# Three moves in an attention and feed-forward kernel: the last turn of y two steps later, taps and a turn of x forward in the filling, the last sums' adds on GpSimd

## The chip, the cores and the metric

The kernel runs on one core of one Trainium2 chip. The time is device microseconds from launch to end, as the median of several executions. One execution was also taken by the hardware profiler; all times within the program below are microseconds from the first instruction of that execution.

## What is computed

The input x has 4 sequences of 512 tokens with 256 numbers each. One layer of gated slot attention is followed by a feed-forward layer with int8 weights, each with a residual sum and a layer norm. Cut to what matters:

```python
h = x                                              # [4, 512, 256]
q, k, v, w = (silu(conv4(h @ W)) for W in (Wq, Wk, Wv, Ww))   # 16 heads of 128, causal 4-tap filter per channel
g = log_sigmoid(h @ Wf1 @ Wf2); beta = sigmoid(h @ Wb); w = l2norm(w)
# scan over 512 steps: two 128x128 states per head, decayed by exp(g), written with beta * w
# s = q @ Sk * SCALE; a = softmax(s); o = a @ Sv
o = rms_norm(o) * norm_w * sigmoid(h @ Wg1 @ Wg2 + bg2)
y = layernorm(x + o.reshape(4, 512, 2048) @ Wo)
fused = silu((y @ w_gate) * s_gate) * ((y @ w_up) * s_up)      # 256 -> 1024
out = layernorm(y + (fused @ w_down) * s_down)                 # 1024 -> 256
```

## The kernel before

The program is written by hand, one instruction stream per engine, and semaphores tie the streams together; the order on each engine is the order of the code. No planner moves anything.

**Attention.** The work is cut into 64 units, 16 heads times 4 sequences, in slots (`slots`): in slot n the unit u1 is projected and convolved, u2 (one slot older) has its scores, u3 its mix, u4 its output. Slots 0 and 1 fill this pipeline, and they also load and turn the input. `turn_x(pe, b)` transposes sequence b of x on TensorE into both banks of `mix_ps`; `high_x` (ScalarE) and `low_x` (VectorE) split it into `hT_hi` and `hT_lo`. `first_products`, `first_copies`, `first_lows` do the same for the two first products of the gates (`f1`, `g1`), and `beta_products`, `beta_flip`, `beta_rows` make beta, in the same banks. In a slot each of w, q, k (index i = 0, 1, 2) is projected by `project(u, i)` (six matmuls of 512 columns), started by `tap(act, u, i)` on ScalarE and finished by three `conv_tap(dve, u, i, k)` on VectorE; `tanh` and `silu_qk` (GpSimd) finish q and k. `grow_U` (a copy and two products, line 567 and 584) grows the keys' factors level by level on VectorE.

**Feed-forward.** 32 steps i, 8 for each sequence b = i // 8. Step i has `gate_and_up(i)` on TensorE, a tanh on ScalarE (line 1287), two fused products on VectorE (lines 1421 and 1426: `gate_mid`, `fused`), the split of `fused` into a high part (ScalarE, line 1281) and a low part (GpSimd, line 1118), and `down(i)`, which TensorE runs two steps later. Between the steps stand the norms of the sequences. For the next sequence's input `turn_y(pe, b)` transposes y into two banks, and `highs(act, b)` and `lows(dve, b)` split it. The table `TURN_AT` says after which step that happens. For sequence 3 it uses the banks `tr_ps` and `V_ps`, in which sequence 0's down products are summed, and so it waits until `residual(dve, 0, c)` has read them, which VectorE does in steps 9 and 10:

```python
            wait(pe, ffn["yT_lo"], b * KT)
            if b == 3:
                pe.wait_ge(ffn["res"], C)
```

The four residuals of a sequence are each a scaled copy out of PSUM (line 483) and an add of y (line 485); `final_stats` takes the statistics, GpSimd raises the variance to -0.5 (`final_rstd`, line 516), `final_norm` (line 505) normalizes, and SyncE stores. In the loop of VectorE `final_norm(0)` follows step 13. After step 31 the order on VectorE is `final_norm(2)`, the residuals of sequence 3, `final_stats(3)`, `final_norm(3)`. TensorE's `gate_and_up(i)` waits until `fused` of step i - 2 is done.

Of the kernel before, what the change touches and what calls it, by code (L numbers as in the profile page):

```python
# [61 lines left out]
def build(nc, x, Wq, Wk, Wv, Ww, cq, ck, cv, Wf1, Wf2, Wb, Wg1, Wg2, bg2, norm_w, Wo,  # L62
# [14 lines left out]
    with ExitStack() as ctx:  # L77
# [364 lines left out]
        TURN_AT = {3: 1, 6: 2, 11: 3}  # L442
# [35 lines left out]

        def residual(dve, b, c):

            dve.wait_ge(ffn["down_ps"], (b + 1) * FT)
            a = acc[:, b * C + c, :]
            nc.vector.scalar_tensor_tensor(a, down_ps(b, c), 0.5, sd_sb[:, :], ALU.mult, ALU.mult).then_inc(ffn["scaled"], 1)
            dve.wait_ge(ffn["scaled"], b * C + c + 1)
            nc.vector.tensor_tensor(a, a, y[:, b * C + c, :], ALU.add).then_inc(ffn["res"], 1)

        def final_stats(dve, b):

            dve.wait_ge(ffn["res"], b * C + C)
# [530 lines left out]
        def _(pool):  # L1020
# [107 lines left out]
        def _(act):  # L1128
# [7 lines left out]
            for s in slots(H, B):  # L1136
# [40 lines left out]
                for r in range(LEVELS):  # L1177
# [16 lines left out]
                    if s.n == 1 and r == 1:  # L1194
                        first_copies(act, 2)
                        beta_exp(act, 2)
                    if u1 and r == 1:
                        if s.n == 0:
                            act.wait_ge(cq_in, 16)
# [12 lines left out]
                    if s.n == 0 and r == 2:  # L1212
                        high_x(act, 1)
# [27 lines left out]
                    if u1 and r == 5:  # L1241
                        if s.n == 0:
                            act.wait_ge(ck_in, 16)
# [56 lines left out]
        def _(dve):  # L1300
# [7 lines left out]
            for s in slots(H, B):  # L1308
# [25 lines left out]
                for r in range(1, LEVELS):  # L1334
# [16 lines left out]
                    if s.n == 0 and r == 2:  # L1351
                        dve.wait_ge(cq_in, 16)
                        dve.wait_ge(ck_in, 16)
                    if s.n == 1 and r == 2:
# [3 lines left out]
                    if s.n == 0 and r == 3:  # L1358
                        low_x(dve, 1)
# [12 lines left out]
                    if u1 and r in (6, 7):  # L1372
# [26 lines left out]
                    if u1 and r == 8:  # L1399
# [17 lines left out]
            for i in range(STEPS):  # L1417
# [33 lines left out]
        def _(pe):  # L1451
# [35 lines left out]
            for s in slots(H, B):  # L1487
# [54 lines left out]
                for r in range(LEVELS):  # L1542
# [46 lines left out]
                    if s.n < 2 and r == 1:  # L1589
                        turn_x(pe, (1, 3)[s.n])  # L1590
# [84 lines left out]
```

## Time and profile before

| what | value |
|---|---|
| median of 3 runs | 1989.41 us (1987.39 to 1990.56) |
| the profiled execution | 1987.3 us, span 1985.6 us |
| TensorE matmul busy | 1921.0 us, 97% |
| VectorE, ScalarE, GpSimd busy | 1774.2, 1395.3, 1333.7 us |
| chain of waits, by engine | TensorE 85%, GpSimd 7%, VectorE 4% |
| granted TensorE clock, mean | 0.987 of full speed |

The time is that of the whole execution; the span runs from the first to the last instruction. Busy shares are means over stages with different limits: the filling (the first 90 us or so), the steady slots of the attention, and the feed-forward stage (from about 1870 us) each have their own. The chain of waits follows the work back from the last instruction, at each step to what released it. The granted clock is the share of TensorE's full 2.4 GHz; a stretch at 0.50 is at 1.2 GHz throughout.

### The profile page before, as it was taken

To read this page: it belongs to the slowest core of one execution; us is meant where nothing else is said; L and a number is where in the kernel's file an instruction comes from. 1 tells how busy PE (TensorE), PEld (TensorE's weight loads), DVE (VectorE), ACT (ScalarE), POOL (GpSimd) and SP (SyncE) were. 2 spreads that over 40 slices of the span, in tenths; PEclk is the share of its full clock that TensorE was granted. 3 is DMA by queue.
4 is the path that set the end of the run, shared out by engine and by line. 5 is a ranking of instruction groups with operands and counts; after the bars stand their busy time and mean duration, and the time that the engine had idled before them with its cause. 6 is when DMAs were issued, how large, how long until landed. Compare 5 with 4: busy or idle time off the path is not lost.

```text
span 1985.6 us, 41492 instructions
## 1 busy us (share of the span) xinstructions
PE 1921.0 (97%) x12192; PEld 1623.8 (82%) x12192; DVE 1774.2 (89%) x4096; ACT 1395.3 (70%) x3986; POOL 1333.7 (67%) x2289
## 2 busy tenths in 40 slices
PE   7999999999999999999999999999999999999897
PEld 5778888888888888888888888888888888887776
DVE  5699999999999999999999999999999999998587
ACT  4467777777777777777777777777777777777543
POOL 5376676777677676767677676767677676766444
PEclk8899999999999999999999999999999999999899
DMA  3021111111111111111111110111111110112300
GB/s 78 1 61 21 27 34 24 26 24 33 26 24 27 27 34 20 30 24 33 27 24 26 27 35 15 36 24 33 23 27 26 24 37 14 25 22 43 63 22 33
DMA packets 53645, 58.51 MB, mean 29 GB/s; under 512 B 14896, under 2 KB 44720, under 8 KB 53424
## 3 DMA queue, kind: packets, MB, share of 16 engines
q0 software_dynamic: 9216, 33.56, 11.5%
q1 hardware_dynamic: 44208, 22.29, 4.1%
q8 instruction: 104, 1.70, 0.3%
q14 instruction: 117, 0.96, 0.2%
HBM read 20.19 MB, written 37.75 MB: 29 GB/s over the span
## 4 chain that ended last, share of the span: by engine, by line
PE 85%; POOL 7%; DVE 4%; issue 2%; ACT 1%; DMA 0%; POOLq 0%; DVEq 0%; ACTq 0%
PE proj_ps L722 15%; PE mix_ps L806 11%; PE V_ps L777 10%; PE work_ps L931 8%; PE work_ps L937 7%; PE tr_ps L746 6%; PE V_ps L755 5%; PE work_ps L1608 5%; PE proj_ps L397 4%; PE work_ps L826 3%; PE mix_ps L813 2%; POOL w_lo L370 2%; PE tr_ps L786 2%; PE work_ps L828 2%; PE proj_ps L1479 1%
## 5 line engine op out<-in xcount | busy, mean ns | idle before, releaser
L591 DVE SCALAR_TENSOR_TENSOR conv<-proj_ps,coefs,conv 128x511 f32<-128x511 f32 (+2 forms) x768 | 561.2, 731 | 9.9 <-ACT conv L347 3.0
L298 POOL TENSOR_TENSOR W<-W,tot 128x256 f32<-128x256 f32 x384 | 256.0, 667 | 245.3 <-PE mix_ps L806 245.1
L1059 POOL TENSOR_TENSOR A_lev<-A,masks 128x256 f32<-128x256 f32 x448 | 319.2, 717 | 0.1
L806 PE MATMUL mix_ps<-W,U 128*128 128x128 f32 x1792 | 294.6, 286 | 9.8 <-POOL W L298 4.3
L777 PE MATMUL V_ps<-A_lev,UT 128*128 128x128 f32 x1792 | 286.6, 283 | 1.4 <-DVE V_ps L687 1.4
L806 PEld LDWEIGHTS mix_ps<-W,U 128*128 128x128 f32 x1792 | 256.2, 192 | 35.7 <-issue 20.2
L715 DVE COPY_PREDICATED A<-masks,mix_ps 128x256 f32<-128x256 uint32 x448 | 268.5, 599 | 6.6 <-PE mix_ps L806 6.5
L584 DVE TENSOR_TENSOR wT<-wT,tot 128x128 f32<-128x128 f32 x768 | 233.2, 343 | 40.3 <-DVE U L567 1.8
L777 PEld LDWEIGHTS V_ps<-A_lev,UT 128*128 128x128 f32 x1792 | 238.0, 193 | 23.2 <-DVE V_ps L687 23.0
L356 ACT ACTIVATE th<-conv 128x512 f32<-128x512 f32 x256 | 162.3, 634 | 104.3 <-DVE conv L591 103.3
L722 PE MATMUL proj_ps<-hT_hi,w_hi 128*128 128x512 f32 x512 | 222.2, 434 | 4.2 <-DVE conv L591 2.4
L567 DVE COPY U<-wT 128x256 f32<-128x256 f32 x448 | 204.5, 457 | 7.2
L429 ACT ACTIVATE UT<-tr_ps 128x512 f32<-128x512 f32 (+1 forms) x256 | 139.1, 543 | 100.2 <-PE tr_ps L746 99.3
L687 DVE TENSOR_TENSOR V_ps<-V_ps,tot 128x256 f32<-128x256 f32 x384 | 163.8, 427 | 50.3 <-PE V_ps L777 50.2
L722 PE MATMUL proj_ps<-hT_hi,w_lo 128*128 128x512 f32 x512 | 203.0, 396 | 0.0
L722 PE MATMUL proj_ps<-hT_lo,w_hi 128*128 128x512 f32 x512 | 202.1, 395 | 0.0
L931 PE MATMUL work_ps<-qk 128*128 128x512 f32 (+3 forms) x512 | 182.2, 458 | 3.7 <-POOL qk L622 2.7
L298 POOL TENSOR_TENSOR W<-W,gT 128x256 f32<-128x256 f32 x64 | 54.2, 846 | 194.0 <-PE mix_ps L806 194.0
L347 ACT ACTIVATE conv<-proj_ps,coefs 128x512 f32<-128x512 f32 x256 | 175.4, 685 | 8.5 <-PE proj_ps L722 8.5
L414 ACT ACTIVATE A<-work_ps,fac 128x512 f32<-128x512 f32 (+3 forms) x256 | 128.0, 529 | 62.9 <-PE work_ps L931 62.6
L660 ACT ACTIVATE y_sb<-work_ps,rms 128x256 f32<-128x256 f32 x256 | 107.3, 471 | 55.0 <-PE work_ps L1608 54.9
L746 PE MATMUL tr_ps<-ident,U 128*128 128x128 f32 x896 | 140.1, 273 | 0.0
(204 smaller groups left out, 4763.2 us busy)
## 6 DMA issues: line engine op xcount, KB each, us to landing
head_sum<-y_sb POOLq DMA_DIRECT2D x64, 512.0 KB, 6.5
w_raw<-in_L_attn_Ww SPq DMA_DIRECT2D x16, 128.0 KB, 2.2
w_raw<-in_L_attn_Wq SPq DMA_DIRECT2D x16, 128.0 KB, 2.2
w_raw<-in_L_attn_Wk SPq DMA_DIRECT2D x16, 128.0 KB, 2.3
w_raw<-in_L_attn_Wv SPq DMA_DIRECT2D x16, 128.0 KB, 2.2
wo_raw<-in_L_attn_Wo SPq DMA_DIRECT2D x16, 128.0 KB, 2.0
head_sum<-in_L_attn_hidden_states SPq DMA_DIRECT2D x1, 2048.0 KB, 10.0
acc<-head_sum SPq DMA_DIRECT2D x4, 512.0 KB, 3.8
```

The source lines that it names most:

```text
L298: nc.gpsimd.tensor_tensor(w, w, block_tot(u3.par, lev, 0), ALU.mult).then_inc(W_step, 1)
L347: nc.scalar.activation(conv[:, CONV_BUF[i], :], proj_ps[:, CONV_BANK[i], :], ACT.Copy, scale=filt(u, i, KW - 1)).then_inc(tap_done, 1)
L567: nc.vector.tensor_copy(Ulev(u, lev).rearrange("p (n e l) -> p n e l", e=2, l=L), merged(X, lev))\
L584: nc.vector.tensor_tensor(x_, x_, odd_tot(u.par, lev, e), ALU.mult).then_inc(U_step, 1)
L591: nc.vector.scalar_tensor_tensor(y_, proj_ps[:, CONV_BANK[i], 0:T - back], filt(u, i, KW - 1 - back), y_, ALU.mult, ALU.add).then_inc(conv ...
L715: nc.vector.copy_predicated(dst, mask_cols(lev).bitcast(U32), mix_cols(lev % 2, lev)).then_inc(mix_done, 1)
L722: last = nc.tensor.matmul(dst, w[:, k, :], x_(k), start=(k == 0 and n == 0), stop=(k == KT - 1 and n == 2))
L746: last = nc.tensor.transpose(tr_ps[:, n * P:(n + 1) * P], block_, ident[:, :])
L777: last = nc.tensor.matmul(dst, UT[:, i % 2, at:at + P], A_lev[:, lev, 2 * p:2 * p + 2, :], start=False, stop=True, skip_group_check=True)
L806: last = nc.tensor.matmul(mix_ps[:, half, p * P:(p + 1) * P], Ulev(u3, lev)[:, p * P:(p + 1) * P], after_odd(W[:, p * T // 2:(p + 1) * T / ...
L931: nc.tensor.matmul(work_ps[:, A_BANK[c], c * P:T], qk[:, 1, c * P:(c + 1) * P], qk[:, 0, c * P:T], start=True, stop=True).then_inc(A_ps_re ...
L1059: nc.gpsimd.tensor_tensor(dst, diag_after_odd(lev), mask_cols(lev), ALU.mult)\
```

## The change

Three places are edited, and no arithmetic is changed.

1. The last turn of y (b = 3) comes after step 13 in place of step 11, on TensorE, ScalarE and VectorE alike.
2. In slot 0 the turn of sequence 1 of x stands ahead of the projection of q, with its split on ScalarE and VectorE moved forward likewise. The first tap of k on ScalarE stands ahead of q's tanh, and k's three taps on VectorE ahead of the first two levels of `grow_U`.
3. At the end, VectorE makes the low part of step 31's `fused`, ahead of `final_norm(2)`; for sequence 3 VectorE only scales, and GpSimd adds y. `final_stats` waits for each sum by itself.

```diff
-        TURN_AT = {3: 1, 6: 2, 11: 3}
+        TURN_AT = {3: 1, 6: 2, 13: 3}
...
+        def last_residuals(pool):
+            for c in range((B - 1) * C, B * C):
+                pool.wait_ge(ffn["scaled"], c + 1)
+                nc.gpsimd.tensor_tensor(acc[:, c, :], acc[:, c, :], y[:, c, :], ALU.add).then_inc(ffn["res"], 1)
...
-            dve.wait_ge(ffn["res"], b * C + C)
             for c in range(C):
+                dve.wait_ge(ffn["res"], b * C + c + 1)
                 nc.vector.bn_stats(bn[:, c, :], acc[:, b * C + c, :]).then_inc(ffn["stats2"], 1)
...
-            for i in range(STEPS):
+            for i in range(STEPS - 1):
...
+            last_residuals(pool)
             final_rstd(pool, B - 1)
...
+                    if s.n == 0 and r == 1:
+                        high_x(act, 1)
+                        act.wait_ge(cq_in, 16)
...
+                    if s.n == 0 and r == 4:
+                        act.wait_ge(ck_in, 16)
+                        tap(act, u1, 2)
                     if u1 and r == 4:
                         tanh(act, u1, 1)
...
+                    if s.n == 0 and r == 4:
+                        for k in range(KW - 1):
+                            conv_tap(dve, u1, 2, k)
...
+            dve.wait_ge(ffn["fused_hi"], STEPS)
+            dve.wait_ge(ffn["fused_lo"], STEPS - 1)
+            i = (STEPS - 1) % 4
+            nc.vector.tensor_tensor(fused_lo[:, i, :], fused[:, i, :], fused_hi[:, i, :].bitcast(F32), ALU.subtract)\
+                .then_inc(ffn["fused_lo"], 1)
             final_norm(dve, B - 2)
             for c in range(C):
-                residual(dve, B - 1, c)
+                residual_scaled(dve, B - 1, c)
...
+                    if s.n == 0 and r == 1:
+                        turn_x(pe, 1)
                     if u1 and r == 1:
                         pe.wait_ge(conv_step, u1.count(12, 3))
```

The line numbers of the changed kernel are 11 to 21 higher from the residuals on.

**TensorE in slot 0.** Before, after the flip of beta of sequence 0: the projection of q, the product of f, the turn (the eight transposes out of `A_lev`, where sequence 1 of x was loaded), the turn of w.

```order
L912 MATMUL mix_ps<-beta,flip 128x16 [waits flip_ready,first_lo,raw_exp]
...
L722 MATMUL proj_ps<-hT_hi,w_hi 128x512 [waits low_done,conv_step]
...
L397 MATMUL proj_ps<-f_hi,wf_hi 128x512 [waits first_lo,wf_low]
...
L845 MATMUL mix_ps<-ident,A_lev 128x128 [waits beta_step,first_sb,x_in_1]
L845 MATMUL mix_ps<-ident,A_lev 128x128 x7
L937 MATMUL work_ps<-ident,wT 128x128 [waits silu_done]
```

In the changed kernel the same place in TensorE's program reads:

```order
L923 MATMUL mix_ps<-beta,flip 128x16 [waits flip_ready,first_lo,raw_exp]
...
L856 MATMUL mix_ps<-ident,A_lev 128x128 [waits beta_step,first_sb,x_in_1]
L856 MATMUL mix_ps<-ident,A_lev 128x128 x7
L733 MATMUL proj_ps<-hT_hi,w_hi 128x512 [waits low_done,conv_step]
...
L397 MATMUL proj_ps<-f_hi,wf_hi 128x512 [waits first_lo,wf_low]
...
L948 MATMUL work_ps<-ident,wT 128x128 [waits silu_done]
```

The eight transposes moved past nine matmuls of 512 columns, and what waits for VectorE's rows of beta now stands ahead of q.

**VectorE in steps 11 to 13 of the feed-forward stage.** Before, from `gate_mid` of step 11 on:

```order
L1421 SCALAR_TENSOR_TENSOR gate_mid<-gate_th,proj_ps 128x512 [waits ffn_tanh]
L1426 SCALAR_TENSOR_TENSOR fused<-gate_mid,sgu,mix_ps 128x512 [waits ffn_fused_lo,ffn_up_ps,ffn_mid]
L469 TENSOR_TENSOR yT_lo<-tr_ps,yT_hi 128x512 [waits ffn_yT_hi]
L469 TENSOR_TENSOR yT_lo<-V_ps,yT_hi 128x512 [waits ffn_yT_hi]
L491 BN_STATS bn<-acc 128x6 [waits ffn_res]
...
L497 TENSOR_SCALAR rs<-mv 128x4 [waits ffn_stats2]
...
L505 TENSOR_SCALAR acc<-acc,mv,rs 128x256 [waits ffn_rstd2]
```

In the changed kernel, from the same `gate_mid` on:

```order
L1435 SCALAR_TENSOR_TENSOR gate_mid<-gate_th,proj_ps 128x512 [waits ffn_tanh]
L1440 SCALAR_TENSOR_TENSOR fused<-gate_mid,sgu,mix_ps 128x512 [waits ffn_fused_lo,ffn_up_ps,ffn_mid]
L502 BN_STATS bn<-acc 128x6 [waits ffn_res] x4
...
L508 TENSOR_SCALAR rs<-mv 128x4 [waits ffn_stats2]
...
L469 TENSOR_TENSOR yT_lo<-tr_ps,yT_hi 128x512 [waits ffn_yT_hi]
L469 TENSOR_TENSOR yT_lo<-V_ps,yT_hi 128x512 [waits ffn_yT_hi]
L516 TENSOR_SCALAR acc<-acc,mv,rs 128x256 [waits ffn_rstd2]
```

The two low parts of y moved from ahead of sequence 0's statistics to just ahead of its norm.

**VectorE at the end.** Before, after `final_norm(2)` (line 505), four pairs of a scaled copy and an add, of which the last is shown:

```order
L505 TENSOR_SCALAR acc<-acc,mv,rs 128x256 [waits ffn_rstd2]
...
L483 SCALAR_TENSOR_TENSOR acc<-work_ps,sd_sb 128x256 [waits ffn_down_ps]
L485 TENSOR_TENSOR acc<-acc,y 128x256 [waits ffn_scaled]
L491 BN_STATS bn<-acc 128x6 [waits ffn_res]
L491 BN_STATS bn<-acc 128x6 x3
```

In the changed kernel:

```order
L1460 TENSOR_TENSOR fused_lo<-fused,fused_hi 128x512 [waits ffn_fused_lo,ffn_fused_hi]
L516 TENSOR_SCALAR acc<-acc,mv,rs 128x256 [waits ffn_rstd2]
L516 TENSOR_SCALAR acc<-acc,mv,rs 128x256 x3
L482 SCALAR_TENSOR_TENSOR acc<-work_ps,sd_sb 128x256 [waits ffn_down_ps] x4
L502 BN_STATS bn<-acc 128x6 [waits ffn_res] x4
```

One subtraction came to VectorE, the four adds left it for GpSimd, and each of the four statistics waits for its own sum.

## Rows read from the trace of the kernel before

**Rows 1.** The page's first line.

```profile
span 1985.6 us, 41492 instructions
```

**Rows 2.** Chain of waits in the filling: start us, us, engine, tile, line.

```profile
29.11 0.69 DVE g_lo L884
...
32.54 1.56 DVE wT L584 x2
...
47.92 3.02 PE mix_ps L722 x12
```

**Rows 3.** TensorE's instructions in time order, slot 0 (last: idle before, releaser).

```profile
18.86 0.48 PE L722 MATMUL proj_ps<-hT_hi,w_hi 128*128 128x512 f32 x1
...
21.88 1.79 PE L845 MATMUL mix_ps<-ident,A_lev 128*128 128x128 f32 x8
...
25.43 0.47 PE L722 MATMUL mix_ps<-hT_hi,setup_hi_sb 128*128 128x512 f32 x1 [1.32 <-DVE hT_lo L860]
```

**Rows 4.** VectorE's instructions in time order, slot 0.

```profile
19.14 0.18 DVE L923 TENSOR_SCALAR beta<-mix_ps 128x32 f32<-128x32 f32 x1
...
34.03 2.30 DVE L591 SCALAR_TENSOR_TENSOR conv<-proj_ps,coefs,conv 128x511 f32<-128x511 f32 x3
...
37.35 0.49 DVE L584 TENSOR_TENSOR wT<-wT,tot 128x128 f32<-128x128 f32 x2
```

**Rows 5.** GpSimd's instructions in time order, slot 0.

```profile
32.64 1.31 POOL L618 TENSOR_TENSOR qk<-th,conv 128x512 f32<-128x512 f32 x1 [5.87 <-ACT th L360]
```

**Rows 6.** Windows: length, busy us by engine, then granted clock, DMA share, GB/s.

```profile
20.00:25.00 5.00, 4.11 (x18) 3.28 (x16) 1.53 (x4) 3.54 (x12) 1.30 (x3) 0.66 0.52 148
...
1910.00:1915.00 5.00, 5.00 (x24) 4.39 (x23) 4.35 (x15) 2.06 (x4) 0.00 (x0) 0.66 0.00 0
```

**Rows 7.** Line 1270, once a slot: ns min/median/max, first and last start.

```profile
L1270 ACT ACTIVATE V<-V_ps x64: 591/593/597, 81.1 to 1845.5; 128x512 f32<-128x512 f32 x64
```

**Rows 8.** TensorE in time order: last turn's first transposes, first matmul of step 16.

```profile
1909.76 0.63 PE L534 MATMUL tr_ps<-ident,y 128*128 128x128 f32 x4 [3.94 <-DVE acc L485]
...
1924.46 0.51 PE L1479 MATMUL proj_ps<-yT_hi,wg_r 128*128 128x512 f32 x1
```

**Rows 9.** VectorE in time order, steps 11 to 13.

```profile
1909.54 0.67 DVE L1421 SCALAR_TENSOR_TENSOR gate_mid<-gate_th,proj_ps 128x512 f32<-128x512 f32 x1
...
1911.06 0.69 DVE L469 TENSOR_TENSOR yT_lo<-tr_ps,yT_hi 128x512 fp32r<-128x512 f32 x1
...
1912.26 1.40 DVE L491 BATCH_NORM_STATS2 bn<-acc 128x6 f32<-128x256 f32 x4
...
1914.75 0.69 DVE L1421 SCALAR_TENSOR_TENSOR gate_mid<-gate_th,proj_ps 128x512 f32<-128x512 f32 x1 [0.47 <-ACT gate_th L1287]
...
1920.67 2.36 DVE L505 TENSOR_SCALAR acc<-acc,mv,rs 128x256 f32<-128x256 f32 x4 [1.39 <-POOL rs L516]
```

**Rows 10.** ScalarE in time order: the high part of step 12.

```profile
1917.68 0.62 ACT L1281 ACTIVATE fused_hi<-fused 128x512 fp32r<-128x512 f32 x1
```

**Rows 11.** The end in time order: GpSimd, TensorE.

```profile
1971.95 1.28 POOL L1118 TENSOR_TENSOR fused_lo<-fused,fused_hi 128x512 fp32r<-128x512 f32 x1 [0.38 <-ACT fused_hi L1281]
...
1973.29 0.39 PE L1462 MATMUL work_ps<-wd_r,fused_hi 128*128 128x256 f32 x1 [0.43 <-POOL fused_lo L1118]
```

**Rows 12.** The end in time order: VectorE.

```profile
1971.13 2.58 DVE L505 TENSOR_SCALAR acc<-acc,mv,rs 128x256 f32<-128x256 f32 x4
1974.54 0.42 DVE L483 SCALAR_TENSOR_TENSOR acc<-work_ps,sd_sb 128x256 f32<-128x256 f32 x1 [0.83 <-PE work_ps L1462]
...
1979.29 0.18 DVE L495 BATCH_NORM_AGGREGATE mv<-bn 128x2 f32<-128x6 f32 x1
...
1980.99 1.38 DVE L505 TENSOR_SCALAR acc<-acc,mv,rs 128x256 f32<-128x256 f32 x4 [1.12 <-POOL rs L516]
```

**Rows 13.** Lines 370 and 485: ns min/median/max, first and last start.

```profile
L370 POOL TENSOR_TENSOR w_lo<-w_raw,w_hi x64: 726/794/862, 6.2 to 1736.0; 128x256 fp32r<-128x256 f32 x64
...
L485 DVE TENSOR_TENSOR acc<-acc,y x16: 424/425/1155, 1904.0 to 1977.4; 128x256 f32<-128x256 f32 x16
```

More of the change, by code:

```diff
@@ L477, in clear_down, with residual_scaled @@
                 nc.vector.memset(down_bank(b, half), 0.0).then_inc(ffn["zero"], 1)
+        def residual_scaled(dve, b, c):
+            dve.wait_ge(ffn["down_ps"], (b + 1) * FT)
+            nc.vector.scalar_tensor_tensor(acc[:, b * C + c, :], down_ps(b, c), 0.5, sd_sb[:, :], ALU.mult, ALU.mult)\
+                .then_inc(ffn["scaled"], 1)
         def residual(dve, b, c):
-            dve.wait_ge(ffn["down_ps"], (b + 1) * FT)
+            residual_scaled(dve, b, c)
+            dve.wait_ge(ffn["scaled"], b * C + c + 1)
             a = acc[:, b * C + c, :]
-            nc.vector.scalar_tensor_tensor(a, down_ps(b, c), 0.5, sd_sb[:, :], ALU.mult, ALU.mult).then_inc(ffn["scaled"], 1)
-            dve.wait_ge(ffn["scaled"], b * C + c + 1)
             nc.vector.tensor_tensor(a, a, y[:, b * C + c, :], ALU.add).then_inc(ffn["res"], 1)
+        def last_residuals(pool):
+            for c in range((B - 1) * C, B * C):
+                pool.wait_ge(ffn["scaled"], c + 1)
+                nc.gpsimd.tensor_tensor(acc[:, c, :], acc[:, c, :], y[:, c, :], ALU.add).then_inc(ffn["res"], 1)
         def final_stats(dve, b):
-            dve.wait_ge(ffn["res"], b * C + C)
             for c in range(C):
+                dve.wait_ge(ffn["res"], b * C + c + 1)
                 nc.vector.bn_stats(bn[:, c, :], acc[:, b * C + c, :]).then_inc(ffn["stats2"], 1)
@@ L1196, in _ @@
                         beta_exp(act, 2)
+                    if s.n == 0 and r == 1:
+                        high_x(act, 1)
+                        act.wait_ge(cq_in, 16)
                     if u1 and r == 1:
-                        if s.n == 0:
-                            act.wait_ge(cq_in, 16)
                         tap(act, u1, 1)
@@ L1211, in _ @@
                         gates(act, u1)
-                    if s.n == 0 and r == 2:
-                        high_x(act, 1)
                     if u1 and r == 3:
@@ L1238, in _ @@
                         first_copies(act, (1, 3)[s.n])
+                    if s.n == 0 and r == 4:
+                        act.wait_ge(ck_in, 16)
+                        tap(act, u1, 2)
                     if u1 and r == 4:
                         tanh(act, u1, 1)
-                    if u1 and r == 5:
-                        if s.n == 0:
-                            act.wait_ge(ck_in, 16)
+                    if u1 and s.n and r == 5:
                         tap(act, u1, 2)
@@ L1353, in _ @@
                         dve.wait_ge(ck_in, 16)
+                        low_x(dve, 1)
                     if s.n == 1 and r == 2:
@@ L1357, in _ @@
                         low_x(dve, 3)
-                    if s.n == 0 and r == 3:
-                        low_x(dve, 1)
                     if s.n == 1 and r == 8:
@@ L1371, in _ @@
                         conv_tap(dve, u1, 1, 1)
-                    if u1 and r in (6, 7):
+                    if u1 and s.n and r in (6, 7):
                         conv_tap(dve, u1, 2, r - 6)
@@ L1398, in _ @@
                         grow_U(dve, u1, 0)
-                    if u1 and r == 8:
+                    if u1 and s.n and r == 8:
                         conv_tap(dve, u1, 2, 2)
@@ L1588, in _ @@
                         beta_flip(pe, 2)
-                    if s.n < 2 and r == 1:
-                        turn_x(pe, (1, 3)[s.n])
+                    if s.n == 1 and r == 1:
+                        turn_x(pe, 3)
                     if s.n < 2 and r == 3:
```

## The prediction

> **What bounds the kernel now.** I read the page's first line and the windows first, then the chain of waits, then each engine in time order at the three edited places, and last the groups by line. The profiled execution took 1987.3 us around a span of 1985.6 [rows 1], 2.1 below the median of 1989.41; I sum against the former and put 2.1 back. Line 1270 comes once a slot, 64 times from 81.1 to 1845.5, so a steady slot is (1845.5 - 81.1) / 63 = 28.01 us [rows 7], and TensorE is the limit of it. No edit touches a steady slot: what an edit saves in the filling or in the feed-forward stage has to reach the end through engines whose order there is unchanged, and then it is carried whole.
>
> In the filling the chain runs over VectorE's pieces for sequence 1, the gates' low part at 29.11, the keys' products at 32.54, and enters TensorE's six-and-six projections at 47.92 [rows 2]. In the feed-forward stage the worst stretch is the last turn: TensorE stands 3.94 us until 1909.76 for VectorE's sums of sequence 0 [rows 8], and in 1910 to 1915 its granted clock is 0.66, a mean of the levels 1.00 and 0.50, so some 68% of it at 1.2 GHz [rows 6].
>
> **A, the filling: 0.9 us gained.** Eight transposes (21.88, 1.79 us) move ahead of the projection of q, whose first matmul stands at 18.86 [rows 3]. They now wait for beta's rows, which VectorE ends at 19.14 + 0.18 = 19.32 [rows 4]. So TensorE's row of turn, q, f and turn of w begins 19.36 - 18.86 = 0.50 later and has the same work in it. In return the 1.32 us that `first_products(1)` waits at 25.43 for the split of sequence 1 [rows 3] goes, because the split is done while q is projected. That is 1.32 - 0.50 = 0.82, with some overlap of pipelined matmuls 0.9. The clock of 0.66 in 20 to 25 [rows 6] stays: the same matmuls lie in it either way. What waits behind the turn is q's projection, and behind that the taps of q; they have later work of VectorE ahead of them.
>
> From the low part at 29.11 on, VectorE has the same work in another order. The three taps of k (34.03, 2.30 us for three) [rows 4] change places with the first levels of the keys' factors, so k's projection is free earlier, but the chain goes on through VectorE and gets nothing from that. One thing can move there: the two products at 32.54 took 1.56 us [rows 2] where the two at 37.35 took 0.49 [rows 4], 1.07 us more. They lay beside GpSimd's product at 32.64, 1.31 us long [rows 5]: two engines on SBUF at once, and VectorE waited. Now taps that read PSUM lie there, but GpSimd's second product, for k, comes earlier too and can hold other products. I take nothing for it and keep plus and minus 1.07 for the bounds. The clock is the other unknown: TensorE's work of k's projection comes earlier and leaves a thinner stretch before 47.92, and if the twelve matmuls there (3.02 us) [rows 2] began at the low level, a fifth of them, 0.6 us, would be lost. Bounds of A: -0.6 to 2.0.
>
> **B, the last turn: 3.2 us gained.** The wait of 3.94 does not vanish whole, because VectorE is busy all that time; it is VectorE's row that decides. Step 11's first product stands at 1909.54, the two low parts follow at 1911.06 and take until 1912.26, that is 1.20 us, then four statistics of 1.40, and step 12's first product comes at 1914.75 after a wait of 0.47 for its tanh [rows 9]. That tanh was late because the turn and its wait stood ahead of step 12's matmuls and these ran at the low clock. After the change TensorE does step 12's matmuls in the old hole, VectorE has no low parts there and the tanh is there in time: step 12's first product moves by 1.20 + 0.47 = 1.67, to 1913.08. Its second product ends two such durations later, 1913.08 + 2 x 0.69 = 1914.46. ScalarE's high part of step 12 stood at 1917.68 [rows 10], because the tanh of step 13 ahead of it was as late as TensorE; in the changed kernel that tanh is done before, and the high part starts at about 1914.5: 3.2 earlier. Behind it stand GpSimd's low part of step 12, GpSimd's power for sequence 0, and `final_norm(0)` on VectorE, which waited 1.39 for the power and started at 1920.67 [rows 9]: 1917.5 now. The two low parts of y (1.20) fit into that wait, and the turn itself (two times 0.63 at low clock) [rows 8] into TensorE's, which has to wait for VectorE's `fused` in steps 12, 13 and 16 anyway. Step 16's first matmul at 1924.46 [rows 8] waits for `fused` of step 14, right behind `final_norm(0)`, and so comes at 1921.2. From there each engine has its old order.
>
> Lower bound 2.0: the low parts are not hidden, and 3.2 - 1.2 remain. Upper bound 3.9: the whole wait of 3.94 goes.
>
> **C, the end: 1.45 us gained.** Step 31's low part took GpSimd 1.28, and TensorE's last products waited 0.43 for it [rows 11]. On VectorE the same subtraction is the one at 1911.06, 0.69 [rows 9]. That gives back at most 1.28 - 0.69 = 0.59 and at least nothing, if step 30's products hold TensorE. `final_norm(2)`, now behind it on VectorE, took 2.58 beside GpSimd's subtraction and 1.38 when GpSimd was idle [rows 12]. So 1971.95 + 0.69 + 1.38 = 1974.02, and the first scaled copy starts there against 1974.54 [rows 12]: 0.5 earlier.
>
> Then four copies and four adds, in turn on VectorE, and the statistics filled 1974.54 to 1979.29 [rows 12], 4.75 us. Now VectorE runs four copies ahead, and the path is the first copy (0.42) [rows 12], four adds on GpSimd, and the last statistics (1.40 / 4 = 0.35) [rows 9], with three handovers, estimated at 0.05 each (beta's rows to the turn, above, likewise). Such an add has no row before: the page's GpSimd product of twice the size took 1.31 [rows 5], so 0.65 from below, and a subtraction of the same size took 0.794 in the median of 64 with 0.862 at most [rows 13], from above. I take 0.70, between them and nearer to the product, whose output is fp32 like the add's where the subtraction rounds to fp32r: 0.42 + 4 x 0.70 + 0.35 + 0.15 = 3.72, and some idle of VectorE between statistics, 3.8. That saves 4.75 - 3.8 = 0.95. The adds are slower on GpSimd (0.425 on VectorE in the median, though 1.155 at most, beside GpSimd) [rows 13], but no copy stands between them any more; from (4.75 - 0.42 - 0.35 - 0.15) / 4 = 0.96 us for an add on, the move would cost time. What follows, the power and the last norm at 1980.99 [rows 12], is the same. With 0.862 an add, 0.3 is left of 0.95, so C lies between 0.8 and 1.65, and I take 0.5 + 0.95 = 1.45.
>
> The Trainium skill, GPSIMD Engine Reference, section "3.1 Elementwise — side-by-side cycle accounting", speaks against giving elementwise work to GpSimd: a two-input add is 1.96 times as slow there as on VectorE. By it an add here would be estimated at 1.96 x 0.425 = 0.83 us, C at 0.9 and the sum at 5.0. The row of the subtraction, 0.794 against VectorE's 0.425 [rows 13], is a ratio of 1.87, of the same kind; the order of the work, not the ratio, is what decides here.
>
> **The sum.** 0.9 + 3.2 + 1.45 = 5.55; 1987.3 - 5.55 = 1981.75, and with 2.1 for the median 1983.8. A difference of 0.2% (4 us) is about what a measurement of this kernel can tell from no change.
>
> **The rivals.**
> 1. *The stall of the last turn moves instead of going.* The low parts come back onto the path ahead of `final_norm(0)`, where they stand now, if the highs on ScalarE are late. For it: they stand in VectorE's row directly ahead of the norm that everything waits for. Against it: the 1.39 wait there [rows 9] is longer than their 1.20. B = 2.0, sum 4.35, time 1985.0. Chance 0.12.
> 2. *The filling gives its gain back.* Products held by GpSimd, or a low clock from 47.92 on: A is 0 to -0.6. For it: 1.07 lost beside GpSimd once already [rows 2, 4]. Sum 4.65 to 3.95, time 1984.7 to 1985.4. Chance 0.22.
> 3. *More is gained.* The 1.07 is saved too: sum 6.6, time 1982.8. Chance 0.12.
> 4. *Slower.* The one mechanism that can do it is the slots' rhythm: a shifted start of the filling lets GpSimd's and VectorE's work of every slot meet differently, as the 1.56 against 0.49 [rows 2, 4] shows such meetings to have a price. 5.55 us over 63 slots is 0.09 us a slot; from there on nothing is gained, and at 0.16 us a slot (0.6% of 28.01 [rows 7]) the kernel is 0.16 x 63 - 5.55 = 4.5 slower, 1993.9. Against it: TensorE sets the slot, its program is unchanged, and a slot's order pulls each engine back to TensorE's pace. Chance 0.05.
>
> **How the numbers follow.** The forecast has 0.49. The unknown costs of the forecast and of rivals 1 to 3 span 1981.9 (A 2.0, B 3.9, C 1.65 together) to 1985.4; the median of three executions adds 1 to 2 us on either side, since those before lay 3.2 apart. I give 1980.0 to 1987.5. Slower by over 0.2% has rival 4's chance, less what lies near zero of it: 0.04. Faster by over 0.2% is below 1985.4: all of the forecast and rival 3 but a tenth (0.55), and two thirds of rivals 1 and 2 (0.19), 0.74; the rest, 0.22, is the same.
>
> **What would show each step.** A: `first_products(1)` at about 24.5 with no wait on the split, the projections of 47.92 at 47. B: no wait of some 4 us before the last turn, a clock near 1.00 in 1905 to 1915, step 16's first matmul 3.2 nearer to the feed-forward stage's start. C: VectorE's subtraction at 0.69, adds on GpSimd of 0.70, 3.8 from the first scaled copy to the first aggregate. Line 1270 every 28.01. The prediction is wrong if a slot's time changes, if GpSimd's adds pass 0.9, or if TensorE still stands for VectorE at the last turn.

## The result, and the profile after

| what | before | changed |
|---|---|---|
| median | 1990.65 us (8 runs, 1986.04 to 1991.64) | 1983.76 us (8 runs, 1982.07 to 1985.34) |
| the profiled execution, its span | 1987.3, 1985.6 us | 1982.07, 1980.3 us |

The ratio is 0.997 with a 95% interval of 0.9959 to 0.9981: 3.8 to 8.2 us faster, 6.0 by the ratio and 6.9 by the medians. Forecast was a gain of 5.6 and a median of 1983.8 against 1989.41. By the medians, that of before came out 1.2 higher over more runs and the gain 1.3 larger; that 1983.76 falls so close to 1983.8 is in part luck, as these two cancel each other.

The page of the changed kernel begins:

```profile
span 1980.3 us, 41493 instructions
```

**The filling.** VectorE's rows of beta and of the second pair of the keys' products, then TensorE around the turn of sequence 1, in time order (start us, us, engine, line, operation; idle before and its releaser at the end), against [rows 3, 4]:

```profile
19.89 0.18 DVE L934 TENSOR_SCALAR beta<-mix_ps 128x32 f32<-128x32 f32 x1
...
35.47 0.49 DVE L595 TENSOR_TENSOR wT<-wT,tot 128x128 f32<-128x128 f32 x2
...
20.23 1.94 PE L856 MATMUL mix_ps<-ident,A_lev 128*128 128x128 f32 x8 [0.46 <-DVE beta L934]
21.82 0.78 PE L733 MATMUL proj_ps<-hT_hi,w_hi 128*128 128x512 f32 x1
...
25.72 0.48 PE L733 MATMUL mix_ps<-hT_hi,setup_hi_sb 128*128 128x512 f32 x1
...
48.39 0.63 PE L733 MATMUL mix_ps<-hT_hi,setup_hi_sb 128*128 128x512 f32 x1
```

The turn now waits 0.46 for beta and the first products of sequence 1 (25.72) wait for nothing; before, they waited 1.32. In this execution beta's rows came 0.75 later than in the profiled one of before (19.14): no edit lies ahead of them, and TensorE's clock rose later there (its matmuls of 512 columns went from 0.63 to 0.39 at about 14.6, at 13.2 before). So stretches are measured from beta's rows on. Measured so, the first products of sequence 1 come 0.46 earlier in this pair of executions and those of sequence 2 (48.39) 0.28, less than the 0.9 of the forecast; most of the filling's gain in this pair lies behind them. The two products that took 1.56 [rows 2] take 0.49 (35.47). The granted clock (the third number from the end, ahead of the DMA share) of the changed kernel, and under it one stretch of before:

```profile
20.00:25.00 5.00, 4.78 (x16) 4.18 (x17) 2.62 (x6) 1.37 (x3) 0.00 (x0) 0.52 0.49 141
...
55.00:65.00 10.00, 9.23 (x60) 8.78 (x60) 3.68 (x8) 5.37 (x18) 0.55 (x1) 0.83 0.01 2
1910.00:1915.00 5.00, 4.55 (x29) 3.90 (x28) 4.85 (x15) 2.30 (x4) 1.56 (x2) 1.00 0.00 0
```

```profile
55.00:65.00 10.00, 9.23 (x53) 9.02 (x53) 3.69 (x8) 4.75 (x12) 0.21 (x1) 0.66 0.01 2
```

1910 to 1915 went from 0.66 [rows 6] to 1.00, which the prediction named; 55 to 65 went from 0.66 to 0.83, which it did not. The slots, against [rows 7]:

```profile
L1282 ACT ACTIVATE V<-V_ps x64: 591/592/599, 79.7 to 1845.0; 128x512 f32<-128x512 f32 x64
```

A slot is (1845.0 - 79.7) / 63 = 28.02 us, 28.01 before.

**The last turn.** VectorE, ScalarE and TensorE in steps 9 to 16, against [rows 8 to 10]:

```profile
1902.40 0.75 DVE L1440 SCALAR_TENSOR_TENSOR fused<-gate_mid,sgu,mix_ps 128x512 f32<-128x512 f32 x1
...
1909.10 0.67 DVE L1435 SCALAR_TENSOR_TENSOR gate_mid<-gate_th,proj_ps 128x512 f32<-128x512 f32 x1
...
1912.53 0.68 DVE L1435 SCALAR_TENSOR_TENSOR gate_mid<-gate_th,proj_ps 128x512 f32<-128x512 f32 x1
...
1917.04 2.35 DVE L516 TENSOR_SCALAR acc<-acc,mv,rs 128x256 f32<-128x256 f32 x4 [0.47 <-POOL rs L527]
...
1914.02 0.64 ACT L1293 ACTIVATE fused_hi<-fused 128x512 fp32r<-128x512 f32 x1 [1.49 <-DVE fused L1440]
...
1906.90 0.50 PE L1498 MATMUL proj_ps<-yT_hi,wg_r 128*128 128x512 f32 x1 [0.44 <-DVE fused L1440]
1910.61 0.50 PE L1498 MATMUL proj_ps<-yT_hi,wg_r 128*128 128x512 f32 x1 [0.45 <-DVE fused L1440]
1912.57 0.60 PE L545 MATMUL tr_ps<-ident,y 128*128 128x128 f32 x4
...
1920.81 0.50 PE L1498 MATMUL proj_ps<-yT_hi,wg_r 128*128 128x512 f32 x1 [0.62 <-DVE fused L1440]
```

The wait of 3.94 ahead of the turn is gone; 0.44, 0.45 and 0.62 stand in its place, at steps 12, 13 and 16, and each ends with VectorE's `fused`. The granted clock of 1.00 in 1910 to 1915 belongs to this: with the wait of 3.94, TensorE's matmuls behind it ran in part at 1.2 GHz. From step 11's first product, step 12's stands at 3.43 (5.21 before), the high part of step 12 at 4.92 (8.14), sequence 0's norm at 7.94 (11.13), step 16 at 11.71 (14.92).

**The end.** VectorE, GpSimd and TensorE, against [rows 11, 12]:

```profile
1966.82 0.75 DVE L1440 SCALAR_TENSOR_TENSOR fused<-gate_mid,sgu,mix_ps 128x512 f32<-128x512 f32 x1
1968.26 0.69 DVE L1460 TENSOR_TENSOR fused_lo<-fused,fused_hi 128x512 fp32r<-128x512 f32 x1 [0.69 <-ACT fused_hi L1293]
1968.87 1.37 DVE L516 TENSOR_SCALAR acc<-acc,mv,rs 128x256 f32<-128x256 f32 x4
1970.26 1.42 DVE L482 SCALAR_TENSOR_TENSOR acc<-work_ps,sd_sb 128x256 f32<-128x256 f32 x4
...
1972.21 0.43 DVE L502 BATCH_NORM_STATS2 bn<-acc 128x6 f32<-128x256 f32 x1 [0.20 <-POOL acc L496]
...
1974.04 0.18 DVE L506 BATCH_NORM_AGGREGATE mv<-bn 128x2 f32<-128x6 f32 x1
...
1970.76 2.77 POOL L496 TENSOR_TENSOR acc<-acc,y 128x256 f32<-128x256 f32 x4 [2.83 <-DVE acc L482]
...
1969.04 0.35 PE L1481 MATMUL work_ps<-wd_r,fused_hi 128*128 128x256 f32 x1
```

The norm of sequence 2 takes 1.37 in place of 2.58, TensorE's last products start with no wait for the low part, four adds take 2.77 (0.69 each), and from the first scaled copy to the first aggregate it is 3.78 (4.75 before).

In this pair of executions the 5.3 us of the span are: beta later, +0.75; beta to the first copy of V, -2.15 (61.96 before, 59.81 now); the 63 slots, +0.9; from the last copy of V to step 9's second product nothing; from there to the end -4.8 (82.72 and 77.90).

### The profile page after: what moved, and what is told of

It reads as the page before. It is cut to its first block, busy times and chain, and to the rows that moved or that the text cites. A ratio compares the mean times of both kernels' runs of the same rounds, so it can differ in the third digit from the quotient of the medians.

```text
span 1980.3 us, 41493 instructions
## 1 busy us (share of the span) xinstructions
PE 1921.4 (97%) x12192; PEld 1623.0 (82%) x12192; DVE 1773.7 (90%) x4093; ACT 1397.1 (71%) x3986; POOL 1335.4 (67%) x2292
## 4 chain that ended last, share of the span: by engine, by line
PE 85%; POOL 8%; DVE 3%; issue 2%; ACT 1%; DMA 0%; POOLq 0%; DVEq 0%; ACTq 0%
PE proj_ps L733 15%; PE mix_ps L817 12%; PE V_ps L788 10%; PE work_ps L942 8%; PE work_ps L948 7%; PE tr_ps L757 7%; PE V_ps L766 5%; PE work_ps L1629 5%; PE proj_ps L397 4%; PE work_ps L837 3%; PE mix_ps L824 2%; POOL w_lo L370 2%; PE tr_ps L797 2%; PE work_ps L839 2%; PE proj_ps L1498 1%
```

## The experiments

Two tables hold what is compared. The first has, from each profile, the distance from beta's rows to the first products of sequence 1 (b1), from the first products of sequence 2 to those of sequence 3 (23), the granted clock of 55 to 65, and the distance from beta's rows to the first and the last copy of V. In the first column, `turn of x` is the one of the filling, and every other turn is the last turn of y.

| profile | moved in the filling | b1 | 23 | clock | first V | last V |
|---|---|---|---|---|---|---|
| before | none | 6.29 | 16.59 | 0.66 | 61.96 | 1826.4 |
| turn two steps | none | 6.67 | 15.32 | 0.83 | 61.22 | 1830.2 |
| end alone | none | 7.24 | 16.44 | 0.68 | 62.83 | 1828.1 |
| turn one step | none | 7.24 | 16.57 | 0.71 | 62.95 | 1828.4 |
| low parts alone | none | 7.25 | 16.54 | 0.69 | 62.83 | 1828.9 |
| turn without low parts | none | 7.24 | 16.60 | 0.71 | 62.94 | 1830.2 |
| turn of x alone | turn | 5.49 | 15.22 | 0.83 | 60.23 | 1827.5 |
| taps alone | taps | 5.39 | 14.90 | 0.83 | 59.53 | 1825.4 |
| filling alone | both | 5.24 | 14.89 | 0.83 | 59.42 | 1824.6 |
| changed | both | 5.83 | 14.92 | 0.83 | 59.81 | 1825.1 |
| norms later | both | 5.29 | 17.36 | 0.66 | 61.92 | 1827.5 |
| adds on GpSimd | both | 5.24 | 14.95 | 0.83 | 59.44 | 1824.6 |
| both of these | both | 5.24 | 14.90 | 0.83 | 59.41 | 1824.5 |
| changed, again | both | 6.43 | 14.99 | 0.83 | 60.69 | 1825.9 |

The second has the feed-forward stage, from step 9's second product on VectorE to step 16's first matmul and to the end of the span, with the ratio of the times to before (95% interval).

| kernel | to step 16 | to the end | ratio |
|---|---|---|---|
| before | 21.58 | 82.72 | |
| changed | 18.41 | 77.90 | 0.997 (0.9959 to 0.9981) |
| turn two steps | 18.41 | 79.47 | 0.9985 (0.9976 to 0.9994) |
| turn one step | 18.45 | 79.60 | 0.998 (0.9972 to 0.9989) |
| low parts alone | 22.45 | 83.50 | 0.9997 (0.9988 to 1.0006) |
| turn without low parts | 21.23 | 82.04 | 0.9992 (0.9983 to 1.0001) |
| end alone | 21.53 | 81.06 | 0.9991 (0.9982 to 0.9999) |
| filling alone | 21.64 | 82.71 | 0.999 (0.9981 to 0.9999) |
| turn of x alone | 21.63 | 82.71 | 0.9995 (0.9986 to 1.0004) |
| taps alone | 22.43 | 83.59 | 0.9992 (0.9984 to 1.0001) |
| norms later | 17.62 | 75.94 | 0.995 (0.9937 to 0.9962) |
| adds on GpSimd | 16.34 | 75.84 | 0.9951 (0.9937 to 0.9964) |
| both of these | 16.02 | 74.28 | 0.9937 (0.9925 to 0.995) |
| changed, again | 18.40 | 77.94 | 0.9958 (0.9946 to 0.9971) |

**The last turn two steps later, alone.**

```diff
-        TURN_AT = {3: 1, 6: 2, 11: 3}
+        TURN_AT = {3: 1, 6: 2, 13: 3}
```

> Only the last turn of y is moved two steps. My theory, that the three parts add up and that VectorE's row decides here: 3.2 us faster than before, ratio 0.9984; step 16's first matmul 11.7 us behind step 11's first product on VectorE (14.92 before), the high part of step 12 4.9 us behind it (8.14 before), no wait of some 4 us on TensorE; the end as before (1.45 us less is not there), the filling as before. Rival, that the stall only moves: 2.0 us, the distance to step 16 is 12.9. Rival, that the whole gain of the change lies here: 6 to 7 us.

VectorE and TensorE of this kernel, in time order:

```profile
1907.93 0.75 DVE L1426 SCALAR_TENSOR_TENSOR fused<-gate_mid,sgu,mix_ps 128x512 f32<-128x512 f32 x1
...
1914.62 0.67 DVE L1421 SCALAR_TENSOR_TENSOR gate_mid<-gate_th,proj_ps 128x512 f32<-128x512 f32 x1
...
1926.34 0.51 PE L1479 MATMUL proj_ps<-yT_hi,wg_r 128*128 128x512 f32 x1 [0.62 <-DVE fused L1426]
```

1926.34 - 1914.62 = 11.72 (11.7 expected), and 82.72 - 79.47 = 3.25 us to the end; the ratio 0.9985 is 3.0 us. The part has the size that it was given, and it is not the whole gain.

**The end, alone.**

```diff
+            last_residuals(pool)
...
+            nc.vector.tensor_tensor(fused_lo[:, i, :], fused[:, i, :], fused_hi[:, i, :].bitcast(F32), ALU.subtract)\
...
-                residual(dve, B - 1, c)
+                residual_scaled(dve, B - 1, c)
...
```

> Only the end is changed: the low part of step 31 on VectorE, the last adds on GpSimd. My theory: 1.6 us faster, ratio 0.9992, within what the times can tell; in the trace 0.6 less from the last fused product to the first scaled copy, and 3.8 from that copy to the first aggregate (4.75 before), with adds of 0.70 on GpSimd. Rival, that the adds are slow on GpSimd: 0.83 each, 4.3 from copy to aggregate and a gain of 1.1.

VectorE at the end of this kernel:

```profile
1972.99 0.75 DVE L1438 SCALAR_TENSOR_TENSOR fused<-gate_mid,sgu,mix_ps 128x512 f32<-128x512 f32 x1
...
1976.44 1.42 DVE L482 SCALAR_TENSOR_TENSOR acc<-work_ps,sd_sb 128x256 f32<-128x256 f32 x4
...
1980.21 0.18 DVE L506 BATCH_NORM_AGGREGATE mv<-bn 128x2 f32<-128x6 f32 x1
```

3.45 from the last fused product to the copy (4.07 before) and 3.77 on to the aggregate: 82.72 - 81.06 = 1.66, with adds of 0.69. With the turn's 3.25 that makes 4.9, and the changed kernel shows 4.8: the two add up.

**The filling, alone.**

```diff
+                    if s.n == 0 and r == 1:
+                        turn_x(pe, 1)
...
+                        tap(act, u1, 2)
...
```

> Only the filling is changed: sequence 1's turn of x, its split and k's taps moved forward. My theory: 0.9 us faster, ratio 0.9995; in the trace the first matmul of sequence 1's first products 5.8 us behind beta's rows (6.29 before), and no wait for the split. Rival, that the filling gives its gain back before the steady slots: the first copy of V out of its bank (the instruction that comes once a slot) stands as far behind beta's rows as before, 62 us. Rival, that the clock's low stretches decide: the distance differs by up to 2 us from one run to the next whether or not the part is in, and goes with the granted clock of the first 90 us, not with the part.

59.42 us from beta's rows to the first copy of V, where the six profiles without the part have 61.22 to 62.95; the ratio 0.999 is 2.0 us. The first rival falls. So does the size: more than 0.9. Of the second rival, the clock, one execution says nothing; the runs below do.

**The last turn one step later.**

```diff
-        TURN_AT = {3: 1, 6: 2, 11: 3}
+        TURN_AT = {3: 1, 6: 2, 12: 3}
```

> Only the last turn of y is moved, by one step. My theory: TensorE has step 12's matmuls ahead of the turn and the sums are done by then, so the turn waits 0.3 us at most; VectorE's low parts stand behind step 12's products, so the norm of sequence 0 comes as early as with two steps: 3.0 us faster, ratio 0.9985, and step 16's first matmul 11.9 us behind step 11's first product. Rival, that a step is not enough: a wait of 1 to 2 us stays on TensorE ahead of the turn, and the gain is 1.5.

TensorE's turn and step 16 of this kernel:

```profile
1912.72 0.63 PE L534 MATMUL tr_ps<-ident,y 128*128 128x128 f32 x4 [0.28 <-DVE acc L485]
...
1924.25 0.50 PE L1479 MATMUL proj_ps<-yT_hi,wg_r 128*128 128x512 f32 x1 [0.72 <-DVE fused L1426]
```

One step does what two do, within 0.13 us of the end: the turn waits 0.28, as expected. The rival falls.

**Low parts and turn taken apart.** First the two low parts on VectorE alone, then the turn and the high parts alone:

```diff
+        LOW_AT = {3: 1, 6: 2, 13: 3}
...
-                if i in TURN_AT:
-                    lows(dve, TURN_AT[i])
+                if i in LOW_AT:
+                    lows(dve, LOW_AT[i])
```

```diff
-        TURN_AT = {3: 1, 6: 2, 11: 3}
+        TURN_AT = {3: 1, 6: 2, 12: 3}
+        LOW_AT = {3: 1, 6: 2, 11: 3}
...
```

> Of the last turn of y only VectorE's two low parts are moved two steps; the turn on TensorE and the high parts on ScalarE stay behind step 11. My theory, that VectorE's first product of step 12 has two things ahead of it and both must go: TensorE still stands 3.9 us ahead of the turn, the tanh of step 12 stays late, and the high part of step 12 stands 8.1 us behind step 11's first product as before; no gain, ratio 1.000. Rival, that the low parts are what costs: 1.2 us faster, ratio 0.9994, and 6.9 us.

> The reverse: the turn on TensorE and the high parts on ScalarE come after step 12, VectorE's two low parts stay behind step 11. My theory: TensorE's wait of 3.9 us goes, but VectorE now waits 1.2 us for the high parts, which stand behind the high part of step 11, and so the first product of step 12 comes no earlier than before (5.5 us behind step 11's, 5.2 before); only the tanh of step 13 no longer holds the high part of step 12, which comes 7.1 us behind (8.1 before): 1.0 us faster, ratio 0.9995, and step 16's first matmul 13.9 us behind (14.9 before, 11.7 with both moved). Rival, that the stall of TensorE is the cost by itself: 3.2 us faster, ratio 0.9984, and 11.7 us.

TensorE's turn in the first:

```profile
1913.97 1.09 PE L535 MATMUL tr_ps<-ident,y 128*128 128x128 f32 x4 [3.94 <-DVE acc L486]
```

VectorE's first low part, and TensorE's step 14, in the second:

```profile
1918.19 0.69 DVE L470 TENSOR_TENSOR yT_lo<-tr_ps,yT_hi 128x512 fp32r<-128x512 f32 x1 [1.18 <-ACT yT_hi L523]
...
1922.84 0.79 PE L1480 MATMUL proj_ps<-yT_hi,wg_r 128*128 128x512 f32 x1 [2.25 <-DVE fused L1427]
```

The low parts alone: the 3.94 stays and nothing is gained (0.9997). The end stands at 83.50, 0.8 later than before, and so it does in the kernel with the taps alone (83.59), which changes nothing here. What differs is the clock behind the wait: in the 5 us from step 11's first product on, the granted clock is 0.50 in these two profiles and 0.66 in the four others that have the wait of 3.94, and 1.00 in the profiles with the last turn and its low parts moved. So the wait costs a stretch at 1.2 GHz besides, of two lengths, and the gain of moving the turn is 3.25 against the shorter and about 4.1 against the longer. The turn alone: TensorE's wait of 3.94 goes, a wait of 2.25 takes its place at step 14 (with a clock of 0.50 in the 2.5 us behind it), and 0.7 us are left (1.0 expected). Moving TensorE's turn by itself does not remove the stall; it comes back two steps later, because VectorE's two low parts, which now wait 1.18 for the high parts, still stand ahead of step 12's products. Both edits are needed for 3.25.

**The turn of x alone, and the taps alone.**

```diff
+                    if s.n == 0 and r == 1:
+                        turn_x(pe, 1)
...
```

```diff
+                    if s.n == 0 and r == 4:
+                        for k in range(KW - 1):
+                            conv_tap(dve, u1, 2, k)
...
```

> Of the filling only the turn of x of sequence 1 and its split are moved forward; k's taps stay. My theory, that the turn carries the gain up to the first products: 5.2 to 5.8 us from beta's rows to the first products of sequence 1 (6.3 to 7.2 without), no wait for the split, and 1.0 to 1.4 us of that left at the first products of sequence 2; total 1 to 1.5 us faster, ratio 0.9994. Rival, that the taps carry it: as before, 6.3 to 7.2.

> Of the filling only k's taps are moved forward; the turn stays. My theory: nothing up to the first products of sequence 2 (28.8 to 29.8 us behind beta's rows, as without), and behind them 0.3 us, as GpSimd cuts its masks and levels earlier and holds VectorE less there: ratio 0.9998. Rival, that the taps bring the second half of the filling's gain: 14.9 us from the first products of sequence 2 to those of sequence 3 (15.3 to 16.6 without), 1 us faster or more. Rival, that the clock decides that stretch: its length goes with the granted clock of 55 to 65 us, and both lengths come with and without the taps.

TensorE's turn and first products of sequence 1 with the turn alone, then with the taps alone:

```profile
20.50 1.94 PE L845 MATMUL mix_ps<-ident,A_lev 128*128 128x128 f32 x8 [0.46 <-DVE beta L923]
...
25.66 0.48 PE L722 MATMUL mix_ps<-hT_hi,setup_hi_sb 128*128 128x512 f32 x1
```

```profile
21.05 1.03 PE L845 MATMUL mix_ps<-ident,A_lev 128*128 128x128 f32 x8
...
24.56 0.47 PE L722 MATMUL mix_ps<-hT_hi,setup_hi_sb 128*128 128x512 f32 x1 [2.04 <-DVE hT_lo L860]
```

With the turn alone the first products stand 5.49 behind beta's rows with no wait. With the taps alone they wait 2.04 and stand at 5.39 all the same, because the granted clock of 20 to 25 was 1.00 in that execution and 0.50 to 0.81 in the others: it says nothing on the first half. Its second half, 14.90, was what the first rival (taps) and the second (clock) both expected; the end of this section tells them apart. VectorE's row ahead of the gates' low part of sequence 2, in the kernel before and with the taps alone:

```profile
51.89 1.47 DVE L602 SCALAR_TENSOR_TENSOR wT<-th,conv 128x256 f32<-128x256 f32 x2
```

```profile
51.47 0.86 DVE L602 SCALAR_TENSOR_TENSOR wT<-th,conv 128x256 f32<-128x256 f32 x2
```

GpSimd's five products for `A_lev` begin at 51.65 before and at 48.45 with the taps, so this row no longer lies beside most of them. The times of the two (0.9995, 0.9992) don't tell them from each other, nor from 1.

**Two edits behind the change.** The waits of 0.62 and 0.45 that are left lead back to VectorE's norm and adds, which gives two more edits on top of the change, alone and together:

```diff
-                if 0 < b < B - 1 and f == 5:
+                if 0 < b < B - 1 and f == 6:
                     final_norm(dve, b - 1)
```

```diff
+                if i >= FT and i // FT - 1 in (0,) and i % FT in (1, 2):
+                    c = (i // FT - 1) * C + 2 * (i % FT) - 2
+                    last_residuals(pool, c, c + 2)
...
-                    residual(dve, b - 1, 2 * f - 2)
-                    residual(dve, b - 1, 2 * f - 1)
+                    for c in (2 * f - 2, 2 * f - 1):
+                        (residual_scaled if b - 1 in (0,) else residual)(dve, b - 1, c)
```

> All of the change, and the norms of sequences 0 and 1 come one step later on VectorE. My theory, that in the changed kernel the norm of sequence 0 (2.35 us) is what step 16 of TensorE waits 0.62 for, and that of sequence 1 what step 24 waits 0.5 for: both waits go, 0.6 to 1.1 us faster than the changed kernel, 70.1 to 70.6 us from step 11's first product on VectorE to the end (71.2 with the change). Rival, that the norm only holds the next step: a wait of as much stands one step later, no gain. For the filling: 14.9 us from the first products of sequence 2 to those of sequence 3, if the taps set it; 15.2 to 16.6 in some run, if it is chance.

> All of the change, and GpSimd adds y to the sums of sequence 0 as well, behind its low parts of steps 9 and 10. My theory: VectorE's adds there (0.42 and 1.16 a step) are what steps 12 and 13 of TensorE wait 0.44 and 0.45 for; these waits go, step 16 comes 1.1 earlier and so does the end. Rival, that GpSimd is full there (1.3 of low part and 1.4 of adds in a step of 2.8): its low parts come late, TensorE waits for them, no gain or 1 us slower. For the filling, as in the run before.

> Both: the norms one step later and y added to the sums of sequence 0 on GpSimd. My theory: TensorE has no wait left from step 11 to step 17, 1.5 to 2.0 us faster than the changed kernel and ratio 0.996 to the kernel before. Rival, GpSimd full: as in the run with the adds alone. For the filling, as in the runs before.

> The changed kernel once more, on the same chip as the three runs before it. My theory, with the sizes that the runs of the parts gave (filling 2.6, turn 3.3, end 1.6): 7.5 us faster than before, ratio 0.9962; 59.4 to 59.8 us from beta's rows to the first copy of V. Rival, that the filling gained 0.9 as predicted: 5.6 us, 0.9972, and 61.5 us.

The norm of sequence 0 and the clock of the filling with the norms one step later:

```profile
1919.59 1.53 DVE L516 TENSOR_SCALAR acc<-acc,mv,rs 128x256 f32<-128x256 f32 x4
```

```profile
55.00:65.00 10.00, 9.22 (x53) 9.02 (x53) 3.69 (x8) 4.47 (x11) 0.00 (x0) 0.66 0.01 2
```

GpSimd's adds for sequence 0, and TensorE's step 16, with the adds on GpSimd:

```profile
1905.30 1.44 POOL L496 TENSOR_TENSOR acc<-acc,y 128x256 f32<-128x256 f32 x2
...
1907.95 1.43 POOL L496 TENSOR_TENSOR acc<-acc,y 128x256 f32<-128x256 f32 x2
...
1918.90 0.50 PE L1501 MATMUL proj_ps<-yT_hi,wg_r 128*128 128x512 f32 x1 [0.16 <-DVE fused L1443]
```

To the end it is 77.90 with the change, 75.94 with the norms later, 75.84 with the adds on GpSimd, 74.28 with both, where TensorE waits nowhere in steps 10 to 29 by the trace. Both single edits gave about 2.0 where 0.6 to 1.1 and 1.1 were expected: the norm also went from 2.35 to 1.53 us, since it no longer lies beside a whole low part of GpSimd, and step 16 came 2.07 earlier with the adds. GpSimd was not full. Together they gave 3.6, where 1.5 to 2.0 were expected, and they beat both kernels: median 1979.35 us, against 1983.38 of the changed kernel and 1991.37 of before on the same chip.

The changed kernel measured again gives 0.9958, 8.0 us by the medians, nearer to the 7.5 of the measured parts than to 5.6, though the interval (0.9946 to 0.9971) reaches to 5.8. Its first copy of V, 60.69 behind beta's rows, lies outside the 59.4 to 59.8 that were expected.

The expectation for the filling failed in one run: with the norms later, and the taps in, the stretch of sequences 2 to 3 took 17.36. TensorE in this stretch, first in the filling alone and then with the norms later (length, busy us by engine, granted clock third from the end):

```profile
47.31:62.20 14.89, 14.11 (x86) 12.79 (x84) 7.14 (x18) 6.15 (x14) 4.40 (x6) 0.86 0.01 2
```

```profile
47.15:64.51 17.36, 16.59 (x85) 14.96 (x84) 7.26 (x18) 6.29 (x14) 4.41 (x6) 0.71 0.00 1
```

The order of the work is the same, the length differs by 2.47 and TensorE's busy time by 2.48: it waits as long in both, and the same matmuls run more slowly at the lower clock. In all 14 profiles the stretch is 14.9 to 15.3 where the clock of 55 to 65 is 0.83, and 16.4 to 17.4 where that is 0.66 to 0.71, with or without the taps.

Cut in two at TensorE's flip of beta of sequence 2, it shows what is the taps' and what is the clock's. Up to the flip it is 9.24 to 9.34 in the seven profiles without the taps, and 8.91 to 9.01 in six of the seven with them (10.03 with the norms later, where the clock was low longest): TensorE waited 0.53 to 0.62 for the gates' low part (`f_lo`) in all seven without and in none with, and a low clock around the first products took part of that back. So the taps bring the 0.3 that was expected. From the flip on it is 5.97 or 5.98 at a clock of 0.71, and 7.18 to 7.36 at 0.53 or 0.54, again with or without the taps: those 1.2 to 1.4 are the clock's.

The 0.83 came in six of seven profiles with the taps and in two of seven without. Whether the taps make it likelier, and how, these counts don't settle.

## Why the prediction came out as it did

**The sum.** Forecast 0.9 + 3.2 + 1.45 = 5.55; the parts measured 2.3 (in the means of six profiles each), 3.25 and 1.65. The mechanism held in its main steps, and the term that was mis-sized is A. One sum of the chances is off: two thirds of the 0.34 of rivals 1 and 2 are 0.23, not 0.19.

**A, the filling.** The step "1.32 - 0.50 = 0.82, with some overlap 0.9" has the right mechanism: the turn waits 0.46, and the wait for the split is gone. Its size is the one of an execution with a short distance: b1 is 6.29 in the profile of before and 7.0 in the mean of the six without the part, 5.5 in the mean of the six with it, so 1.4; at one clock, 0.66 in 20 to 25, it is 6.29 against 5.24, so 1.05. The step "k's projection is free earlier, but the chain gets nothing from that" held up to the first products of sequence 2 (22.5 from those of sequence 1 without the part, 22.7 with it: 0.2 lost). What failed is that nothing was put behind 47.92: the stretch from sequence 2 to sequence 3 is 16.34 in the mean without the part and 15.34 with it, 1.0. Of that 0.3 is the taps', because VectorE's row ahead of the gates' low part is shorter (it makes up for the 0.2 lost ahead of it), and the rest goes with the clock, with the doubt told above. To the first copy of V the means are 62.5 and 60.1, a gain of 2.3; to the last copy 1828.7 and 1825.4, 3.3, but the further 1.0 comes from two profiles without the part whose 63 slots took 1767.3 and 1769.0, and is not shown to be the part's. The products that GpSimd had held, taken at nothing, did come down from 1.56 to 0.49; other work of VectorE took that up (two copies ahead of such products took 0.72 and 0.66, where they took 0.32 and 0.23), as the bound of plus and minus 1.07 allowed. From the gates' low part to the row behind the last level of the keys' factors VectorE takes 13.4 us in both kernels.

**B, the last turn.** Forecast from step 11's first product and measured: step 12's at 3.54 and 3.43, the high part at 4.96 and 4.92, the norm at 7.96 and 7.94, step 16 at 11.66 and 11.71. That VectorE's row decides and not TensorE's turn is shown by taking the two apart: neither half gives 3.2. The waits of steps 12, 13 and 16 are where the forecast had them. Rival 1, low parts back on the path, didn't occur: they end before the power does, and VectorE still waits 0.47.

**C, the end.** Forecast 0.5 and 0.95, measured 0.62 and 0.97. An add took 0.69, where 0.70 was forecast between 0.65 and 0.862. By the rule of the Trainium skill (GPSIMD Engine Reference, "3.1 Elementwise — side-by-side cycle accounting") an add would have been 0.83, an estimate; 0.69 against VectorE's 0.425 is a ratio of 1.6, and the measurement decides. The slower engine still gained. Here the copies and the adds now run side by side; with sequence 0 the adds left VectorE's row, which `fused` waits in.

**The other rivals.** Rival 2 (filling given back) occurred in one of its causes and not in its result: the clock ahead of the first products of sequence 2 was 0.50 to 0.52 in the 2.5 us before them in all seven profiles with the taps, where it was 1.00 in those without, and their twelve matmuls took 0.2 to 0.5 longer (1.5 with the norms later). On the mean the filling still gained 2.3; with the norms later its first copy of V stood at 61.92, as in the profile of before. Rival 4 (slots longer) didn't occur: a slot is 28.02. Rival 3, more than forecast, had 6.6, which lies between the 6.0 and the 6.9 that were measured, but the mechanism that it named did not bring it: the 1.07 was saved on its row and not on the path.

## What to carry to other kernels

When a wait on one engine is to be removed, follow the row of the engine that it waits for: here moving TensorE's turn, with its wait of 3.94 us, was worth 0.7 by itself, and 3.25 once VectorE's two low parts moved as well. After such a move look for the next waits and what precedes their releaser; two more edits of that kind gave 4 us. A term of 1 us in a stretch with a changing clock should be sized from several executions, not from one.

## What the runs showed of the hardware

The granted clock of the filling differs between executions of work in one order: 0.50 to 0.69 in 20 to 25 over six profiles with the same filling, and beta's rows to the first copy of V take 59.4 to 61.9 in them. In the profile of the last turn two steps later the 28 us behind the first copy of V ran at 0.87 and the 63 slots took 1769.0, 3.7 more than in those of the end alone and of the changed kernel (1765.3), where that stretch ran at 1.00. A difference of 0.003 in an execution's mean clock goes with some 3 us: 1980.3 at 0.989 and 1983.6 at 0.986 in two executions of the changed kernel. In the feed-forward stage the clock fell to 0.50 after TensorE's waits of 3.94 and 2.25, and was 1.00 after the waits of 0.28 to 0.72 around the last turn.

VectorE's sum of two operands in SBUF took 0.42, and 1.15 beside GpSimd's low part; four norms took 2.35 to 2.58 beside one, 1.53 partly beside it, and 1.37 alone.
